# Storing the output tiles of an FFN from another engine's DMA queue

### Which function is being tuned?

```python
x = x + attn(layernorm(x), Wqkv, Wo)
n = layernorm(x)
p, idx = top_k(softmax(n @ W_gate.T), 2); route = one_hot(idx) @ (p / sum(p))
y = n @ W_base.T + b_base + ((n @ A.T) * route) @ B * SCALING
return x + y
```

### Which lines change?

The loop of stores leaves SyncE's stream. ScalarE issues the store of tile n - 3 as the last thing of its step n (n from 3), and the last one behind its last step. ScalarE's stream issues no other transfer after the first two of the kernel. Waits of the other engines, buffers and arithmetic stay as they are.

```diff
--- before.py
+++ after.py
@@ -479,11 +479,6 @@
             for c in (2, 3):
                 load_heads(c)
                 sp.dma_start(x2_of(c), x_rows[c]).then_inc(x2_in[c], 16)
-            with sp.Fori(0, NT // 2) as i:
-                for s in range(2):
-                    sp.wait_ge(y_ready, i * 2 + s + 1)
-                    plain_next()
-                    sp.dma_start(out_rows[bass.ds(i * 2 + s, 1)].rearrange("n p d -> (n p) d"), y_sb[:, s]).then_inc(out_sem[s], 16)
             for s in range(2):
                 sp.wait_ge(out_sem[s], 16 * (NT // 2))
 
@@ -836,6 +831,11 @@
                     act.wait_ge(z_full, at_loop(n - 1, i, 2))
                 nc.scalar.copy(hwT[:, n % 2], psum[:, 5, 0:P]).then_inc(hwT_ready, 1)
 
+            def store_out(n, i):
+                act.wait_ge(y_ready, at_loop(n + 1, i, 2))
+                act.dma_start(out_rows[bass.ds(at_loop(n, i, 2), 1)].rearrange("n p d -> (n p) d"), y_sb[:, n % 2]
+                              ).then_inc(out_sem[n % 2], 16)
+
             def ffn_step(n, i=None):
                 if 2 <= n <= NT:
                     copy_xn2T(n - 1, i)
@@ -845,6 +845,8 @@
                     guess(n, i)
                 if 1 <= n <= NT:
                     second_weight(n - 1, i)
+                if 3 <= n:
+                    store_out(n - 3, i)
 
             step(1)
             for b in range(B):
@@ -866,6 +868,7 @@
                         ffn_step(QT * c + s, i)
             ffn_step(NT)
             ffn_step(NT + 1)
+            store_out(NT - 1, None)
 
 
         @block.vector
```

### What did one profiled run look like?

How to read it: one execution, slowest core, us unless ns; L and a number is a source line. 1 busy time by engine, 2 the same in 40 slices (tenths; PEclk the granted TensorE clock), 3 DMA queues, 4 the chain that set the end, 5 groups by cost and what they waited for, 6 DMA issues and landing times.

```text
span 788.3 us, 16078 instructions
## 1 busy us (share of the span) xinstructions
PE 691.0 (88%) x4224; PEld 299.5 (38%) x4224; DVE 576.1 (73%) x1851; ACT 356.9 (45%) x493; POOL 187.6 (24%) x340
## 2 busy tenths in 40 slices
PE   4486535989999999999999999999999996699997
PEld 2243212333344344344334334334433453355553
DVE  6175344989988988989898998898892372366664
ACT  2133010246676666676666666666666410011111
POOL 0010101132242242133233224224233311222221
PEclk9888677999999999999999999999999999699999
DMA  9559799111043052062061085500000189400001
GB/s 235 71 150 128 113 129 224 67 37 64 31 59 55 29 70 43 27 74 52 16 96 39 16 108 91 84 30 16 15 29 30 37 141 162 117 27 27 27 27 53
DMA packets 37592, 56.06 MB, mean 71 GB/s; under 512 B 6028, under 2 KB 19468, under 8 KB 37524
## 3 DMA queue, kind: packets, MB, share of 16 engines
q1 hardware_dynamic: 35468, 49.17, 35.1%
q0 software_dynamic: 1792, 6.29, 2.4%
q10 hardware_dynamic: 288, 0.07, 0.0%
HBM read 35.72 MB, written 19.79 MB: 70 GB/s over the span
## 4 chain that ended last, share of the span: by engine, by line
PE 67%; DMA 14%; DVE 11%; issue 4%; SPq 3%; ACT 1%; DVEq 0%; POOL 0%; POOLq 0%; ACTq 0%
PE psum L606 19%; PE psum L561 16%; PE psum L588 9%; PE psum L630 5%; PE psum L652 5%; DMA q_dram<-work 4%; PE psum L585 4%; DMA arena<-q_dram 4%; DMA x_sb<-in_x 4%; DVE psum L967 3%; PE psum L522 3%; DMA out<-wqkv_sb 3%; DVE negm L972 2%; PE psum L647 1%; PE psum L662 1%
## 5 line engine op out<-in xcount | busy, mean ns | idle before, releaser
L791 ACT ACTIVATE work<-psum 128x1024 f32<-128x1024 f32 (+1 forms) x320 | 289.7, 943 | 161.6 <-PE psum L588 136.2
L967 DVE CUSTOM_DVE_ANT_0 psum<-psum,future 128x384 f32<-128x384 f32 (+3 forms) x512 | 240.0, 517 | 33.1 <-PE psum L561 26.2
L561 PE MATMUL psum<-k_op,arena 106*128 106x512 bf16 (+3 forms) x768 | 209.5, 331 | 35.6 <-DMA arena<-q_dram 20.2
L972 DVE TENSOR_REDUCE negm<-psum 128x1 f32<-128x512 f32 x256 | 163.1, 684 | 29.1 <-PE psum L561 28.4
L606 PE MATMUL psum<-work,v_op 128*32 128x512 f32 (+3 forms) x1536 | 164.3, 500 | 0.4 <-POOL work L1152 0.4
L588 PE MATMUL psum<-arena,k_op 109*128 (+4 forms) x640 | 158.6, 316 | 1.0 <-ACT work L791 0.8
L1152 POOL TENSOR_SCALAR_AFFINE_SELECT work<-work 128x512 f32<-128x512 f32 x128 | 81.6, 637 | 276.5 <-ACT work L791 276.5
L561 PEld LDWEIGHTS psum<-k_op,arena 106*128 (+1 forms) x768 | 69.9, 97 | 192.7 <-issue 95.7
L522 PE MATMUL psum<-work,wqkv_sb 128*128 128x512 f32 (+1 forms) x160 | 83.1, 642 | 15.9 <-issue 15.2
L585 PE MATMUL psum<-arena,k_op 116*128 (+1 forms) x512 | 85.1, 221 | 0.0
L588 PEld LDWEIGHTS psum<-arena,k_op 109*128 109x128 bf16 x640 | 60.3, 98 | 35.7 <-ACT work L791 8.9
(11 more groups left out here) (84 smaller groups left out, 453.1 us busy)
## 6 DMA issues: line engine op xcount, KB each, us to landing
o_dram<-o_sb SPq DMA_DIRECT2D x32, 256.0 KB
q_dram<-work POOLq DMA_DIRECT2D x16, 384.0 KB, 3.1
arena<-q_dram SPq DMA_DIRECT2D x12, 512.0 KB, 17.8
arena<-q_dram SPq DMA_DIRECT2D x48, 128.0 KB, 5.9
arena<-o_dram SPq DMA_DIRECT2D x32, 128.0 KB, 8.9
arena<-rcp_dram SPq DMA_DIRECT2D x32, 128.0 KB, 9.4
out<-wqkv_sb SPq DMA_DIRECT2D x16, 256.0 KB, 2.0
x_sb<-in_x SPq DMA_DIRECT2D x3, 1024.0 KB, 9.0
```

The lines of the kernel that those rows point to most:

```text
L561: last = nc.tensor.matmul(bank[:, a * width:(a + 1) * width], q_op[0:ROW_MAX, bass.ds(col, P)], k_op[0:ROW_MAX, b, k0:k0 + width], start=T ...
L791: nc.scalar.activation(probs[:, n % 4, heads * hp:heads * (hp + 1), 0:w], src, ACT.Exp).then_inc(exp_done, 1)
L967: last = nc.vector.tensor_tensor_reduce(keys, keys, future[:, CH - width:CH], -1.0, 3e38, ALU.add, ALU.min, negm[:, late, 0, j * QT + t:j ...
L972: nc.vector.tensor_reduce(dst, psum[:, idx % NSB, 0:len(js) * width].rearrange("p (a k) -> p a k", a=len(js)), AX_X, ALU.max, negate=True) ...
```

### How fast was the old version?

| what | value |
|---|---|
| time, median of 3 runs | 789.41 us (787.32 to 790.63) |
| span of the profiled execution (its own time is not listed apart from the three) | 788.3 us |
| TensorE busy over the span | 691.0 us, 88% |
| VectorE, ScalarE, GpSimd busy | 576.1, 356.9, 187.6 us |
| SyncE issues the loads of chunks 2 and 3 | 635.24 to 654.40 us |
| `finish` of tile 0 and tile 1 (L1076) start | 640.53 and 649.36 us |
| SyncE issues the first output store | 654.81 us |
| operands of `finish` of tile 2 ready, but for the buffer | 658.98 us |
| `finish` of tile 2 starts | 676.77 us |
| ScalarE is through `second_weight` of step 3 (L831) | 646.81 us |
| granted clock of TensorE, 655 to 665, 665 to 670, 670 to 680, 680 to 685 us | 1.00, 0.83, 0.50, 0.81 |
| share of the 16 DMA engines in use, 640 to 675 us | 1.04 to 1.11 (full) |
| landing of an output store, least, median, most | 2.0, 2.0, 21.9 us |

### Did it help?

The kernel now needs 2.3% less time.

The kernel with the stores on ScalarE's queue took 771.15 us, the median of 4 runs (768.09 to 772.32), against 789.15 us (787.32 to 790.63) for the kernel before in the same comparison. The ratio is 0.9765, 95% interval 0.974 to 0.9791, which is 18.5 us of 789.15 (16.5 to 20.5).

The account below looks back on a forecast made before the run. The prediction took TensorE to bound the FFN stage at 9.21 us per base product, with one hole ahead caused by the late first store. Removing it saves 16.9 us: 789.4 - 16.9 = 772.5 us, range 770 to 779.

Parts of the forecast that it names:

- landing in 3 to 7 us: FFN stage, 256 KB stores on ScalarE's queue: estimated to land in 3 to 7 us beside SyncE's loads, removing the wait.
- What bounds the stage: FFN stage: TensorE bounds it, a base product starting every 9.21 us, with one hole of 14.51 us ahead of that.
- The size, 16.9 us: Base product behind the hole: would end at 666.45 us in place of 683.39, a gain of 16.9 us.
- Half clock: Base product after TensorE's 14.51 us wait: runs at half clock, 5.88 us in place of 3.60.
- The loads arrive in time: Chunks 2 and 3: loads all in by 677 us, chunk 2's needed at about 681, so no new hole.
- The issue fits ScalarE's idle time: Store issue on ScalarE: under half a microsecond, fitting into its 2.48 us of idle time before the next copy.
- The way to the other side: FFN stores: SyncE's backlog keeps the hole whole, 16 issues add 0.5 us each, about 797 us; slower: 0.03.

### Why was the prediction right, and which step of it missed?

The main cause is one wait. Before, the store of output tile 0 stood in SyncE's queue behind all loads of chunks 2 and 3. Its data were ready at 641.2 us (640.53 + 0.68), but SyncE was issuing loads and came to it only at 654.8 us, and it landed 21.9 us after that. It held the buffer that tile 2 needed 17.8 us too long, and TensorE stood 14.5 us and then ran one product at a lowered clock, in 5.88 us in place of 3.60. With the stores on ScalarE's queue that wait is gone, and the stage from the issue of the last attention store to the end of the span is 17.5 us shorter (162.9 to 145.4). With only the first two stores moved the kernel took 772.14 us (770.67 to 774.3), against 771.15 (768.09 to 772.32) with all of them, so the gain is that wait and not something in each of the 16 steps.

The step that the prediction had wrong, a landing in 3 to 7 us, can be read from GpSimd's stores. Their landing in the kernel before, issued from 56 to 80, from 86 to 95 and from 94 to 116 us (KB each, median us to landing):

```profile
q_dram<-work POOLq DMA_DIRECT2D x2, 384.0 KB, 13.5
...
q_dram<-work POOLq DMA_DIRECT2D x2, 384.0 KB, 3.0
...
q_dram<-work POOLq DMA_DIRECT2D x2, 384.0 KB, 14.7
```

Step by step:

- **What bounds the stage.** The prediction said TensorE, at 9.21 us a tile, with one hole ahead of it. It held: after the change the base product starts every 9.20 us without a hole, and no transfer stands in the chain of the stage.
- **The size, 16.9 us.** It was the end of the delayed product (683.39 us) against where the step of 9.21 us would have put it (666.45). Counted from the last attention store, that product ended 58.00 us behind it before (683.39 - 625.39) and 41.05 us after (661.67 - 620.62): 16.95 us. The measured ratio gives 18.5 us, interval 16.5 to 20.5. The forecast of 772.5 us is 1.4 us above the measured 771.15, and its gain lies inside that interval. The 17.5 us of the stage leave 0.6 us behind the last product of TensorE: from the end of the last base product to the end of the span it was 788.3 - 782.02 = 6.28 us and is 766.0 - 760.29 = 5.71. They lie behind the last `finish`, from whose end to the end of the span it was 3.1 us (788.3 - 785.19) and is 2.5 (766.0 - 763.47); which part of the last store's way they were was not tested.
- **Half clock.** The prediction said that the delayed product ran at half clock, 5.88 us, and took it at 3.60 us in the sum. The size held: the base products of the stage take 3.60 us after the change, and TensorE's busy time fell by 2.5 us. Half clock was a little too strong: TensorE had no matmul from 663 to 677.5 us, in which the granted clock fell from 1.00 over 0.83 to 0.50; it was still 0.50 to 680 us and 0.81 from 680 to 685, so the product ran in part above half. After the change it is 1.00 from 630 to 680 us.
- **Landing in 3 to 7 us: wrong.** The prediction took GpSimd's 384 KB stores, 3.0 us, as the measure for a queue of its own beside full DMA engines, since SyncE's 512 KB loads took 20.7 in the same window of 60 to 160 us. These medians come from different moments. The lines ahead of this list have GpSimd's stores by stretch: 13.5, 3.0 and 14.7 us. From 86 to 95 us no packet of SyncE's queue moved; in the other two stretches its loads filled the engines (104.1% and 98.2% of their time). So the trace of the kernel before had 12.1 to 15.5 us for a store beside full engines (7.6 for one sent near the end of the loads), and 3.0 us was the quiet figure. The stores on ScalarE's queue took 9.8, 13.6 and 10.3 us while SyncE's loads filled the DMA engines, 3.3 us as the loads ran out, and 2.0 to 2.1 us afterwards. That the time came out right in spite of this step was luck in part: the sum needed no more than a landing within the 12.3 us from the store's issue (641.84) to the use of its buffer (654.12), and 9.8 left 2.5 us. The second store made VectorE wait 1.6 us, and some 1.5 us more would have reached TensorE. When the first store was sent one step later on the same queue, it took 13.4 us, and the kernel 781.26 us.
- **The loads arrive in time: right.** No engine waited for a load of chunk 2 or 3, with four stores of 256 KB sent while they were under way.
- **The issue fits ScalarE's idle time: right.** An issue took 0.34 to 0.37 us, and ScalarE's idle time before the copy behind the first issue was 2.63 us, where it had been 2.62.
- **The way to the other side, a backlog that holds the engines whatever the queue, about 797 us: did not come.** Issued as late as in the kernel before but on ScalarE's queue, the store landed in 13.4 us in place of 21.9. The Trainium skill states the rule in DMA: Bandwidth & Descriptors, section Queues, rings and completion order: each DMA engine takes turns between the queues that have work for it, a packet at a time. The trace agrees with it only in part. Of two transfers issued together, the 256 KB on the empty queue landed in 9.8 us and the 128 KB on the full one in 16.9, and from 649 to 652 us packets of both queues moved. But from its issue at 641.84 to 649 us the store moved none, while the other queue moved 580 from 642 us on. The measurement decides: a queue of its own did not bring a share at once, and why was not tested.

How the gain divides, by the length of the stage: the stores on ScalarE's queue with the first one issued about as late as before (1.3 us later) took it from 162.9 to 154.6 us, 8.3 us, and the issue one step earlier to 145.4, another 9.2. The gain as a whole does not need the other engine: with all stores left on SyncE and only the first two put ahead of the loads of chunk 3, the stage took 145.6 us (767.6 - 622.03) and the kernel 772.26 us. What had cost some 17 us was that the first store stood behind all the loads.

The Trainium skill says in DMA: Bandwidth & Descriptors, section Issuing engines are not separate DMA queues, that issuing from several engines at once saves only the time of initiating. For this case the measurement decides otherwise: the store that left 1.3 us later than before, but from another engine, landed 8.5 us sooner (13.4 against 21.9 us) because it was not behind the other queue's backlog.

### What carries over to other kernels?

A small transfer on which a buffer depends must not stand behind a burst of bulk loads in the same queue; look at the most, not the median, of its landing times (here 21.9 us against 2.0). And when one transfer is to be the measure for another, take it from a moment of the same load: the median of 3.0 us that the prediction went by was that of quiet moments; beside bulk loads the same stores took 12 us and more. Two cures brought the same here: put it ahead of the loads that are needed last, or give it another queue, whose issue must find idle time on that engine. Another queue shortens the wait but does not end it while the DMA engines are full, so send the transfer as early as its data allow. Price a hole from the end of the delayed work: a wait of 14.5 us of TensorE cost 17, as the clock had dropped meanwhile.

### What did the runs show of the hardware?

- Beside a full backlog, 256 KB on a queue of their own took 9.8 to 13.6 us, five to seven times the 2.0 us of a quiet stage, but less than 256 KB on the queue with the backlog (18.1 to 21.9 us behind all the loads). GpSimd's stores of 384 KB behave alike: 12.1 to 15.5 us beside SyncE's bulk loads (7.6 us for one sent near their end), 3.0 us without them.
- Most of that time passes before the first packet. The store issued at 641.84 us moved nothing until 649 us and all its 144 packets by 652; the two issued at 655.00 us, when the first store went a step later, moved nothing until 664 us, and then took 45.1% of the engines' time beside 59.2% for the loads. What the first packet waits for was not tested.
- On the full queue a store lands with what was issued just ahead of it: 14.3 us where the 1 MB load ahead took 13.9, and 21.9 us where the load ahead took 22.2.
